# Experts' loop in groups of 4, 4, 4, 2, 2 tiles, with the local norm inside the stage and a new order of its side work

## The edit

The loop's last group of four tiles becomes two groups of two, with matmuls and gelus 256 tokens wide; the loop has 160 slots. Projections, convolutions and silus of the last four tiles are cut the same way. The local norm is computed inside the stage, four tiles at a time (`r_stats`, `r_combine`, `r_power`, `r_apply`), and writes `r`, which takes the place of `y`; the local stage's first weights are loaded by the sync engine once the last "down" is done, into the memory of the experts' weights. `local_start` is gone. All four tables are written out anew, entry by entry; from slot 162, behind the loop, they hold what is cut out below. The skip term of tiles 12 and 13 moves from TensorE to GpSimd (`SKIP_BY_PE` 12 to 14), and `squares` has memory of its own.

```diff
-        SLOTS = GROUPS * PAIRS
-        DT_TILES = (range(0, 8), range(8, 12), range(12, 16))
+        FOURS = ((0, 4), (4, 8), (8, 12), (12, 14), (14, 16))
+        OUTS = FOURS
+        SLOTS = len(FOURS) * PAIRS
+        SKIP_BY_PE = 14
+        DT_TILES = (range(0, 8), range(8, 12), range(12, 14), range(14, 16))
...
-        OUTS = ((0, 4), (4, 8), (8, 12), (12, 14), (14, 16))
-        SKIP_BY_PE = 12
...
-        prepare(0, 83)
-        prepare(1, 85)
-        for j in range(7):
-            finish(j, 87 + 4 * j)
-            prepare(j + 2, 89 + 4 * j)
-        finish(7, 115)
-        for j in (8, 9, 10):
-            prepare(j + 1, 117 + 4 * (j - 8))
-            finish(j, 119 + 4 * (j - 8))
...
+        PE_AT = {
...
+            150: [("carry", 8, 0), ("conv", 3, 3)],
+            162: [("tok", 9, 0), ("seg", 9, 0), ("seg", 10, 0), ("sums", 2, 0), ("intra", 8, 0), ("tok",
+                10, 0), ("carry", 9, 0), ("u", 4, 0), ("intra", 9, 0), ("dt", 3, 0), ("conv", 4, 0),
+                ("z", 3, 0), ("conv", 4, 1), ("seg", 11, 0), ("conv", 4, 2), ("yT", 1, 0), ("z", 4, 0),
+                ("carry", 10, 0), ("tok", 11, 0), ("intra", 10, 0), ("tok", 12, 0), ("conv", 4, 3),
...
+        DVE_AT = {
...
+            162: [("stats", 4), ("finish_y", 8), ("mixes", 9), ("apply", 3), ("carried", 9), ("mixes",
...
+                ("carried", 15), ("finish_y", 14), ("finish_y", 15), ("add_out", 2), ("square_sums", 3),
+                ("r_stats", 2), ("square_sums", 4), ("r_apply", 1), ("add_out", 3), ("add_out", 4),
+                ("r_stats", 3), ("r_stats", 4), ("r_combine", 2), ("r_combine", 3), ("r_apply", 2),
+                ("r_apply", 3)],
+        }
...
+                for k in range(4):
+                    sp.wait_ge(down_done[k], len(FOURS) * USES)
+                w.sync_load(sp, d, 0)
+                sp.dma_start(g.mask[:], d["c_local_mask"]).then_inc(g.local_in, 16)
+                sp.dma_start(g.shift, d["c_shift"]).then_inc(g.local_in, 16)
+                sp.dma_start(g.first, d["c_first"]).then_inc(g.local_in, 16)
...
-                    pe.matmul(ps[:, k % 4, :], g.moe_w1[:, e, c * P:(c + 1) * P], xT[:, grp * BANK:(grp + 1) * BANK],
+                    pe.matmul(ps[:, k % 4, 0:width(grp)], g.moe_w1[:, e, c * P:(c + 1) * P], xT[:, columns(grp)],
                               start=True, stop=True).then_inc(up_ready[k % 4], 1)
...
-                        act.activation(hidden[:, k % 4, :], ps[:, k % 4, :], ACT.Gelu_apprx_tanh,
+                        act.activation(hidden[:, k % 4, 0:width(grp)], ps[:, k % 4, 0:width(grp)], ACT.Gelu_apprx_tanh,
...
+                def r_stats(q):
+                    a, b = OUTS[q]
+                    after(dve, "out", q)
+                    for tile in range(a, b):
+                        r_norms[tile // 4].tile_stats(dve, tile % 4, g.x[:, tile, :])
+
+                def r_combine(n):
+                    r_norms[n].combine(dve, step)
+                    r_norms[n].fold_eps(dve)
+
+                def r_apply(n):
+                    after(dve, "u", n)
+                    if n == 3:
+                        after(dve, "u", 4)
+                    r_norms[n].vector_scale(dve, g.x[:, 4 * n:4 * n + 4, :], y[:, 4 * n:4 * n + 4, :])
...
-        local_start(nc, g, d, r, mask, w)
```

More of the change, by code:

```diff
@@ L844, in stage_moe @@
         side_ready = s.sem("side_ready")
-        u_norms = [LayerNorm(s, f"u{k}", tiles) for k, tiles in enumerate((SEQ_TILES, 4, 4))]
+        u_norms = [LayerNorm(s, f"u{k}", tiles) for k, tiles in enumerate((SEQ_TILES, 4, 2, 2))]
         copied = s.sem("copied")
@@ L873, in stage_moe @@
         norms = [LayerNorm(s, f"ln{b}", SEQ_TILES) for b in range(BATCH)]
+        r_norms = [LayerNorm(s, f"r{n}", 4) for n in range(TILES // 4)]
         GROUPS = BATCH * SEQ // BANK
@@ L895, in stage_moe @@
-        GATE_SILU = [4] * 4 + [5] * 4 + [10] * 4
-        OUTS = ((0, 4), (4, 8), (8, 12), (12, 14), (14, 16))
-        SKIP_BY_PE = 12
[L900 to L980, removed]
@@ L1000, in stage_moe @@
[L1000 to L1043, removed]
@@ new lines, in stage_moe @@
+        SECOND = {2: 1, 3: 2, 4: 3}
+        SILUS = [("conv", c, 0, 8) for c in range(C_CONV_CHUNKS)] + [("gate", 0, 0, 4), ("gate", 0, 4, 8)]
+        for a, b in FOURS[2:]:
+            SILUS += [("conv", c, a, b) for c in range(C_CONV_CHUNKS)] + [("gate", 0, a, b)]
+        SILUS = SILUS[:-1]
+        TOKEN_SILU = [3] * 8 + [9] * 4 + [14] * 2 + [19] * 2
+        GATE_SILU = [4] * 4 + [5] * 4 + [10] * 4 + [15] * 2
+        PE_AT = {
+            64: [("w", 0, 0)],
+            65: [("w", 1, 0)],
+            69: [("u", 0, 0)],
+            70: [("u", 1, 0)],
+            71: [("conv", 0, 0)],
+            72: [("dt", 0, 0), ("conv", 0, 1)],
+            73: [("conv", 0, 2), ("conv", 0, 3)],
+            75: [("conv", 1, 0)],
+            76: [("conv", 1, 1)],
+            77: [("conv", 1, 2)],
+            80: [("conv", 1, 3)],
+            82: [("z", 0, 0)],
+            83: [("z", 0, 1)],
+            85: [("seg", 0, 0), ("seg", 1, 0)],
+            90: [("sums", 0, 0)],
+            91: [("tok", 0, 0), ("tok", 1, 0)],
+            92: [("tok", 2, 0)],
+            93: [("carry", 0, 0)],
+            94: [("intra", 0, 0)],
+            95: [("seg", 2, 0)],
+            97: [("carry", 1, 0)],
+            99: [("intra", 1, 0)],
+            100: [("z", 1, 0)],
+            103: [("z", 1, 1)],
+            105: [("u", 2, 0), ("seg", 3, 0)],
+            106: [("carry", 2, 0)],
+            108: [("tok", 3, 0), ("intra", 2, 0)],
+            109: [("dt", 1, 0), ("conv", 2, 0)],
+            110: [("z", 2, 0), ("carry", 3, 0)],
+            111: [("seg", 4, 0), ("seg", 5, 0), ("intra", 3, 0)],
+            112: [("tok", 4, 0), ("conv", 2, 1)],
+            115: [("tok", 5, 0)],
+            116: [("conv", 2, 2)],
+            117: [("carry", 4, 0)],
+            120: [("wo", 0, 0)],
+            122: [("yT", 0, 0), ("intra", 4, 0)],
+            123: [("yT", 0, 1)],
+            124: [("conv", 2, 3)],
+            125: [("tok", 6, 0)],
+            127: [("carry", 5, 0)],
+            129: [("seg", 6, 0), ("carry", 6, 0)],
+            131: [("out", 0, 0)],
+            132: [("tok", 7, 0)],
+            133: [("u", 3, 0)],
+            134: [("intra", 5, 0)],
+            135: [("conv", 3, 0)],
+            137: [("conv", 3, 1), ("dt", 2, 0)],
+            139: [("carry", 7, 0), ("sums", 1, 0)],
+            143: [("seg", 7, 0), ("z", 2, 1), ("seg", 8, 0), ("intra", 6, 0)],
+            144: [("intra", 7, 0), ("tok", 8, 0), ("conv", 3, 2)],
+            150: [("carry", 8, 0), ("conv", 3, 3)],
[3 more added lines that the diff above has]
+                ("carry", 10, 0), ("tok", 11, 0), ("intra", 10, 0), ("tok", 12, 0), ("conv", 4, 3),
+                ("tok", 13, 0), ("seg", 12, 0), ("seg", 13, 0), ("yT", 1, 1), ("carry", 11, 0),
+                ("intra", 11, 0), ("carry", 12, 0), ("out", 1, 0), ("yT", 2, 0), ("sums", 3, 0),
+                ("intra", 12, 0), ("seg", 14, 0), ("seg", 15, 0), ("tok", 14, 0), ("carry", 13, 0),
+                ("yT", 2, 1), ("tok", 15, 0), ("intra", 13, 0), ("carry", 14, 0), ("intra", 14, 0),
+                ("out", 2, 0), ("carry", 15, 0), ("intra", 15, 0), ("yT", 3, 0), ("yT", 4, 0), ("out",
+                3, 0), ("out", 4, 0)],
+        }
@@ new lines, in stage_moe @@
+        ACT_AT = {
+            66: [("take", ("w", 0, 0))],
+            68: [("take", ("w", 1, 0))],
+            70: [("take", ("u", 0, 0)), ("take", ("u", 1, 0))],
+            72: [("take", ("conv", 0, 0)), ("take", ("conv", 0, 1))],
+            73: [("take", ("conv", 0, 2))],
+            74: [("take", ("conv", 0, 3))],
+            76: [("rate", 0), ("step_exp", 0)],
+            77: [("take", ("conv", 1, 0)), ("take", ("conv", 1, 1)), ("triangles", 0)],
+            81: [("take", ("conv", 1, 2)), ("take", ("conv", 1, 3)), ("hyper", 0), ("triangles", 1)],
+            83: [("take", ("z", 0, 0)), ("hyper", 1)],
+            84: [("hyper", 2)],
+            86: [("take", ("z", 0, 1)), ("take", ("seg", 0, 0))],
+            88: [("hyper", 3)],
+            90: [("take", ("seg", 1, 0)), ("take", ("sums", 0, 0)), ("triangles", 2)],
+            91: [("take", ("tok", 0, 0)), ("take", ("tok", 1, 0))],
+            92: [("hyper", 4), ("triangles", 3)],
+            93: [("take", ("tok", 2, 0))],
+            96: [("take", ("seg", 2, 0))],
+            98: [("triangles", 4)],
+            102: [("take", ("z", 1, 0))],
+            103: [("take", ("z", 1, 1))],
+            105: [("hyper", 5), ("take", ("u", 2, 0))],
+            107: [("take", ("seg", 3, 0))],
+            108: [("take", ("tok", 3, 0)), ("triangles", 5)],
+            109: [("take", ("conv", 2, 0))],
+            111: [("take", ("z", 2, 0)), ("step_exp", 1), ("take", ("seg", 4, 0)), ("take", ("seg", 5,
+                0))],
+            113: [("take", ("tok", 4, 0))],
+            114: [("take", ("conv", 2, 1))],
```

(194 more changed lines are left out.)

102 lines of the change are left out of this document (42 added, 60 removed).

## What the kernel has to compute

```python
x = x + _L0_attn_ref(_layernorm(x), ...)     # causal attention, 16 heads
x = x + _L0_ffn_ref(_layernorm(x), ...)      # 8 experts, every token through each:
    # h = gelu(x @ W1[e]); out = sum_e w[t, e] * (h @ W2[e])      128 -> 512 -> 128
x = x + _L1_attn_ref(_layernorm(x), ...)     # projections, 4-tap causal convolution, silu,
    # scan h = h * dA + dt*x (x) B; y = h . C + D*x; gate with silu(z), rms norm, W_out
x = x + _L1_ffn_ref(_layernorm(x), ...)      # x = layernorm(x), then two layers of
    # local attention (window 64) and a gated MLP
```

## The kernel as it stood

| | before |
|---|---|
| time, median of 3 | 1154.69 us |
| profiled execution's own time, and its span | 1154.68 us, 1152.9 us |
| TensorE (PE) busy | 968.6 us, 84% |
| VectorE (DVE) busy | 749.7 us, 65% |
| ScalarE (ACT) busy | 651.9 us, 57% |
| GpSimd (POOL) busy | 351.3 us, 30% |
| first and last "up" matmul of the experts start at | 330.4 us, 637.3 us |

### Its profile

One profiled execution on the slowest core, in us unless ns is written; L12 is line 12 of the kernel. 1 busy time (PEld: TensorE's weight loads), 2 busy tenths in 40 slices (PEclk: granted clock), 3 DMA queues, 4 the chain that ended last, 5 costly groups with the idle time before them and its releaser, 6 DMA issues. The chain is left out here.

```text
span 1152.9 us, 20848 instructions
## 1 busy us (share of the span) xinstructions
PE 968.6 (84%) x7934; PEld 625.3 (54%) x7934; DVE 749.7 (65%) x1359; ACT 651.9 (57%) x948; POOL 351.3 (30%) x408
## 2 busy tenths in 40 slices
PE   5547888888779999999899774799887988988887
PEld 5312332332267777777678563366666544666655
DVE  3858888785042222665755676789885558998753
ACT  2404666678644434897776442867653357756431
POOL 0011332223200000013224242475770136658302
PEclk9957999999879999999999877999998999999979
DMA  4341110000400000000000003012112000121101
GB/s 147 106 114 29 31 35 24 3 2 3 151 20 1 1 1 1 1 1 1 1 1 2 0 1 97 10 29 51 36 32 78 10 1 20 29 56 34 29 1 37
DMA packets 29013, 35.29 MB, mean 31 GB/s; under 512 B 9838, under 2 KB 19182, under 8 KB 28654
## 3 DMA queue, kind: packets, MB, share of 16 engines
q1 hardware_dynamic: 26836, 29.78, 9.5%
q10 hardware_dynamic: 2080, 4.19, 1.2%
HBM read 21.58 MB, written 4.19 MB: 22 GB/s over the span
## 5 line engine op out<-in xcount | busy, mean ns | idle before, releaser
L660 ACT ACTIVATE hd_probs<-hd_ring 128x1024 f32<-128x1024 f32 (+1 forms) x192 | 148.1, 814 | 86.4 <-PE hd_ring L593 84.4
L1364 PEld LDWEIGHTS moe_ps<-early_moe_w,moe_hidden 128*128 128x128 f32 x1024 | 134.3, 191 | 60.5 <-issue 59.3
L1540 ACT ACTIVATE moe_hidden<-moe_ps,moe_b 128x512 f32<-128x512 f32 x128 | 87.6, 690 | 93.4 <-PE moe_ps L1353 93.2
L1364 PE MATMUL moe_ps<-early_moe_w,moe_hidden 128*128 128x128 f32 x1024 | 135.1, 275 | 0.0
L1353 PE MATMUL moe_ps<-moe_xT,early_moe_w 128*128 128x512 f32 x256 | 133.5, 604 | 0.0
L678 DVE TENSOR_REDUCE hd_block_max<-hd_ring 128x2 f32<-128x1024 f32 x96 | 115.9, 1219 | 15.1 <-PE hd_ring L572 8.2
L2039 POOL TENSOR_TENSOR la_turned<-la_qk,loc_turn 128x512 f32<-128x512 f32 x64 | 102.5, 1623 | 68.8 <-PE la_A L2113 64.1
L1607 DVE SCALAR_TENSOR_TENSOR all_x<-moe_ps,moe_weight,all_x 128x128 f32<-128x128 f32 x128 | 36.0, 344 | 108.7 <-PE moe_ps L1364 108.7
L572 PE MATMUL hd_ring<-att_ka,att_qa 48*128 48x512 bf16 (+3 forms) x384 | 66.4, 360 | 35.5 <-PEq L57 19.3
L542 POOL TENSOR_SCALAR_AFFINE_SELECT hd_probs<-hd_probs 128x256 f32<-128x256 f32 x128 | 50.6, 405 | 134.4 <-ACT hd_probs L660 133.1
L2047 POOL TENSOR_TENSOR la_turned<-la_turned,la_norm 128x1024 f32<-128x1024 f32 x32 | 78.7, 2459 | 28.5 <-DVE la_turned L2292 28.5
(11 more groups left out here) (344 smaller groups left out, 2163.8 us busy)
## 6 DMA issues: line engine op xcount, KB each, us to landing
la_v_before<-la_v SPq DMA_DIRECT2D x60, 130.0 KB, 2.3
att_parts<-prj_parts SPq DMA_DIRECT2D x24, 128.0 KB, 2.4
att_qa<-att_parts SPq DMA_DIRECT2D x96, 32.0 KB
early_moe_w<-L_ffn_W ACTq DMA_DIRECT2D x1, 2048.0 KB, 9.6
loc_turn<-c_local_turn SPq DMA_DIRECT2D x2, 1024.0 KB, 6.2
att_ka<-att_parts SPq DMA_DIRECT2D x16, 96.0 KB
loc_wqkv<-L_ffn_wqkv SPq DMA_DIRECT2D x6, 256.0 KB, 3.0
att_ka<-att_parts SPq DMA_DIRECT2D x16, 64.0 KB
```

The source lines that it names most:

```text
L660: act.activation(probs[:, n // 2 % A_PROBS, :, p, 0:w], ring[:, buf, :, 0:w], ACT.Exp).then_inc(free[buf], 1)
L1364: mm = pe.matmul(ps[:, EO + e % 2, tl * P:(tl + 1) * P], hidden[:, k % 4, tl * P:(tl + 1) * P], g.moe_w2[:, e, c, :], start=(c == 0 and tl ...
L1540: act.activation(hidden[:, k % 4, :], ps[:, k % 4, :], ACT.Gelu_apprx_tanh, bias=b1[:, e, c:c + 1]).then_inc(gelu_done[k % 4], 1)
```

## Measured

Run time went down by 2.3%.

The changed kernel takes 1127.91 us (median of four runs, 1126.06 to 1129.63), 26.8 us less than the 1154.72 us of the kernel before in the same comparison: ratio 0.9767, 95% interval 0.9749 to 0.9786. The profiled execution took 1129.63 us, with a span of 1127.8 us. It was the slowest of the four.

What follows compares the result with a forecast made beforehand. The prediction took TensorE to bound the loop and VectorE the tail. Tail 5 us won with 2 lost in the loop, about 3, plus 4 to 5 at the norm: 1154.7 less 8 gives 1147 us, range 1133 to 1159.

Steps and rivals of the forecast that it cites:

- loop: In the experts' loop: extra half-wide slot costs set against saved table loads and fewer waiting projections; net 2 us lost.
- tail: Behind the loop: VectorE sets it, with about 56 us of work; some 61 us in place of 66.
- norm: Between scan output and local stage: statistics and loads move ahead, 8 us of the 12.7 us stay; 4 to 5 us won.
- TensorE sets the pace in the loop: Until the loop's end near 638 us TensorE is the limit, busy for 56.39 of the last 58 us.
- The loop ends near 640 us, 2 us later: End of the experts' loop: half-wide slot costs against steps and projections moved; near 640 us, 2 us lost.
- Half-wide slots cost ScalarE some 7 us and TensorE some 5, as shorter matmuls hide their weight loads worse: In the loop, 64 half-wide slots replace 32: about 7 us more on ScalarE, some 5 us on TensorE.
- The tail wins 5 us: Behind the loop: VectorE's 46.0 us plus two steps and most of the norm, less half the projections; 5 us won.
- 4 to 5 us won at the norm: Before the local stage's first matmul: half the norm's application, two combinings, power and block change stay; 4 to 5 us won.
- The feared other side, ScalarE as the limit of the half-wide slots: In half-wide slots ScalarE becomes the limit and TensorE stalls, 15 us lost, giving 1160 us; slower was given 0.20.

## Afterwards

### Why the prediction was wrong: the loop's own gain was left out

The forecast was 1147 us, 8 us won; 26.8 us were won. Its direction held. Of its three terms, loop, tail and norm, the loop's was wrong, and the tail's came out by luck.

The main cause of the measured outcome: TensorE fills the experts' loop, and the change takes scan work out of it into a tail in which TensorE had stood and run at a low clock. The loop became 17.8 us shorter (313.2 to 295.4), the tail 4.5 us shorter although it got more work (57.7 to 53.1), the change of stage 4.5 us shorter (12.1 to 7.6).

- **"TensorE sets the pace in the loop": right.** Before, it was busy for 304.5 of the loop's 313.2 us, in the changed kernel for 293.2 of 295.4.
- **"The loop ends near 640 us, 2 us later": wrong, and this is the step that failed.** The forecast counted seven scan steps behind the loop in place of five as table loads saved, to be set against costs. But where TensorE sets the pace, each step that leaves gives back the time of its own matmuls: TensorE's busy time in the loop fell by 11.3 us (net: the output of four tiles left as well, and the projections of two came in), and its idle time by 6.5 us. Of that idle time the forecast saw little, as it read only the loop's last 58 us; from 540 to 580 us TensorE had been busy for 35.5 of 40. With two steps put back into the loop alone the kernel took 1138.7 us, 10.8 more: the loop grew by 11.2 us, of which 8.9 were TensorE busy, and the tail shrank by 2.1. What made up the other 6.6 us of the loop's gain, 4.2 of them idle time, stays open: before, TensorE had waited in the loop for the scan's carried state on VectorE (4.2 us in all), and after for it only once, 0.4 us. The loop's old end was also misread: near 637 us its last "up" matmul starts, while the last expert's addition ended at 643.55 us. The miss does not come from that: the last "up" matmul itself moved from 637.3 to 626.4 us.
- **"Half-wide slots cost ScalarE some 7 us and TensorE some 5, as shorter matmuls hide their weight loads worse": the first right, the second wrong.** All gelus took 94.3 us after 87.6. No row of the kernel before shows the 5 us, and they did not come about: a slot without side work took TensorE 0.88 us at half width and 1.75 at full: no loss.
- **"The tail wins 5 us": the size right by luck, the reason not.** It won 4.5 us. The forecast had VectorE set it, with 56 us of work in 61 us; it had 47.9 in 53.1, and with the norm's work taken out of the tail, 44.1 us on VectorE, the tail was only 1.0 us shorter. What changed is that TensorE no longer stands for the last four tiles (waits of 6.4 and 5.1 us before, none above 3.1 us after), since only two tiles' projections wait there, as forecast, and that its granted clock rose from 0.79 to 0.94. The skip term of two tiles that went to GpSimd took 3.1 us of matmuls out of the tail; what that alone is worth was not measured. With the last four tiles as one group again the tail took 64.4 and, in a second order, 67.5 us, the kernels 1143.8 and 1147.9 us. The loops of these two took 299.1 and 299.4 us, some 14 less than before the change. So without the split the moved steps still win in the loop, but the tail gives 6.7 to 9.8 us of it back. How much of that loss is the split's and how much that of the two orders is open.
- **"4 to 5 us won at the norm": right.** The change of stage became 4.5 us shorter; with the norm and its loads in a block of their own again the kernel took 1133.5 us, 5.6 more.
- **The feared other side, ScalarE as the limit of the half-wide slots, did not come about.** It was busy for 182.3 us of the loop's 295.4, less than the 197.2 before, as its largest groups of table loads fell from 19 and 12 to 11 and 5. TensorE idled for 2.2 us in the whole loop.

With that one term put right the sum fits: 8 us won, with 17.8 won in the loop in place of the 2 lost, makes 27.8 against the measured 26.8. Shares of the three parts cannot be told so closely: taken back one at a time they cost 10.8 us (two steps), 15.9 or 20.0 (the split, in other orders) and 5.6 (the norm), in all more than the 26.8, so they hang together.

On the clock the Trainium skill says, on its page "TensorE: Matmul & The Clock Gate", section "What's actually happening", that the default state is throttled and that activity releases the throttle. The tail's granted clocks, 0.79 with long waits and 0.94 with short ones, agree.

### What to carry to other kernels

Work moved from a stretch that one engine fills to one in which that engine waits can be worth nearly the full time of that work on that engine: here two scan steps took 11.2 us in the full loop and 2.1 us in the tail. Price it first, before side effects such as table loads. In the stretch that takes it up, let the last piece of a dependent chain be small, and keep finished pieces' work back to run while that chain goes through. Do not add up busy times of pipelined matmuls over groups; read the spacing between starts. Summed so, the experts' matmuls in the loop seem to have risen from 268.6 to 278.8 us, while two half-wide slots took 1.76 us where one of full width took 1.75.

### What the runs showed of the hardware that was not expected

A wait of TensorE can cost more than its length. In the loop of the kernel whose last four tiles were one group again (1143.8 us) it stood for 2.4 us, and then ran for almost 5 us at a mean granted clock of 0.64, a mix of its two levels of 1.2 and 2.4 GHz: its stretches before, during and after the wait, and a pair of "up" matmuls right after it (1.92 us) and one later (1.02 us). At a granted clock of 1.00 the work of these 4.8 us would have taken 3.1, so the low clock cost some 1.7 us beside the wait, by an estimate from these rows.

```profile
580.00:583.60 3.60, 3.60 (x24) 2.92 (x22) 3.53 (x5) 2.05 (x6) 3.44 (x4) 1.00 0.00 0
583.70:586.10 2.40, 0.00 (x0) 0.00 (x0) 2.37 (x4) 1.48 (x3) 1.34 (x2) 1.00 0.00 0
586.20:591.00 4.80, 4.80 (x19) 3.60 (x19) 0.25 (x1) 3.18 (x4) 0.00 (x0) 0.64 0.00 0
591.00:596.00 5.00, 5.00 (x36) 4.04 (x35) 4.67 (x17) 2.62 (x8) 0.00 (x0) 1.00 0.02 3
```
```profile
587.32 1.92 PE L1396 MATMUL moe_ps<-moe_xT,all_arena 128*128 128x512 f32 x2
...
592.34 1.02 PE L1396 MATMUL moe_ps<-moe_xT,all_arena 128*128 128x512 f32 x2
```

A change of ScalarE's table cost only the load. In the kernel before, a load that began at 603.15 us and took 1.28 us was followed by the gelu at 604.45 us, 0.02 us behind it; the load at 600.08 us began 0.01 us behind the gelu ahead of it. The Trainium skill, page "ScalarE: Activation LUTs", section "What ACT_TABLE_LOAD costs", gives about 1283 ns for the load, which agrees, and some 1380 ns of drain beside it, which this trace does not show; the trace decides.
